# A fused two-layer kernel: the shared feed-forward opens with three units of one chunk, and its first weights are loaded inside attention's last step

## The chip, the core and the metric

The kernel runs on one core of a Trainium2 chip, as one program written engine by engine: TensorE (PE) does matmuls and transpositions, VectorE (DVE), ScalarE (ACT) and GpSimd (POOL) do the elementwise work, and SyncE (SP) issues most of the DMAs. Semaphores alone order the engines against one another; within an engine, instructions run in the order in which they are written. The metric is the device time of one execution in microseconds. About 1% is what a measurement of this kernel can tell from no change.

## What is computed

The input `x` has 2 batches of 1024 tokens with 256 features. The reference makes two passes of attention and feed-forward, with a residual after each:

```python
x = x + attn_a(layernorm(x))      # 16 heads of 16, one shared key/value head, causal
x = x + ffn(layernorm(x))
x = x + attn_b(layernorm(x))      # 16 heads of 16, ALiBi bias, causal
x = x + ffn(layernorm(x))

def ffn(x):                       # the same weights in both layers
    shared = silu(x @ sw1.T) * (x @ sw2.T) @ sw3.T          # 1024 hidden features
    scores = sigmoid(x @ router_w.T)                        # 8 experts
    top = top_k(scores + expert_bias, 2); w = scores[top] / sum(scores[top])
    routed = sum over the 2 experts of w * expert(x)        # 128 hidden features each
    return shared + routed
```

All products are in float32 accuracy: an operand is split into a high and a low part, and a product is three matmuls (high x high, low x high, high x low).

## The kernel before

**Names.** The 2048 tokens form 16 tiles of 128 and 4 chunks of 512 (`c`). Attention of a layer runs in 8 steps (`STEPS`), 4 per batch, each for 4 heads. A step has 12 pieces of keys and queries (`QUADS`); the first piece of each key tile `kt` (0 to 7) has a causal block, which POOL masks (`mask_exponentials`). The shared feed-forward is cut into 8 units of 128 hidden features, each 384 KB of weights, and 32 items (`e`), an item being one unit on one chunk: `up` (12 matmuls), `gate`/silu on ACT, the product `hf` on DVE, its high part `hh` on ACT, its low part `hl` on DVE, `down` (12 smaller matmuls). The unit weights lie in a ring of slots (`RING` = 3) and are split into high and low parts: the first three units by POOL (`split_unit`), the others by ACT and DVE.

**End of attention.** A step gives for each half of the queries (part 0, part 1) unnormalised sums in `ou`. SP gathers the row sums (`gather_sums`), DVE inverts them (`invert`), SP writes the inverses out and spreads them (`spread_inverses`), and POOL multiplies (`divide`), behind the masks of key tiles 2 and 6 of the next step (`DIVIDE_BEHIND`). The last step has no next step: DVE divides (`divide_last`). Of the output projection, tiles 0 to 7 (batch 0) run inside the last step; tiles 8 to 11 need part 0 of the last step, tiles 12 to 15 part 1.

**The junction (`between`).** Each chunk is projected and added to the residual `xs` (`add_projection`), its statistics are taken (`stats`), POOL computes the reciprocal root (`rstds`), DVE normalises into `xn`, PE transposes, ACT and DVE take the high and low parts (`x_hi`, `lows`). PE then multiplies the chunk with the router (`route`), ACT applies the sigmoid, PE transposes the scores. Before the change PE runs here: transpose chunk 0, projections 8 and 9, transpose chunk 1, projections 10 and 11, `up` of item 0, the router on chunks 0 and 1, transpose chunk 2, projections 12 to 15, the router on chunk 2, transpose chunk 3, the router on chunk 3, `up` of item 1, the scores. Only then comes the item loop, one `up` ahead of one `down`.

**The routing on DVE.** Choosing experts and finding source rows takes eight stages of `route` and six of `find`, all on DVE, put behind the items by tables (`ROUTE_BEHIND`, `FIND_BEHIND`); they also need two small products on PE (`count_ranks`, `find_sources`). The expert weights (8 of 384 KB) are split by POOL (6, right after the units) and by ACT and DVE (2, `EXPERT_BEHIND`). After 16 items the routed part begins on PE.

**Order.** Everything is written out by hand per engine; no scheduler changes it. The functions below carry the line numbers of the profile.

## Time and profile before

| | |
|---|---|
| time, median of 3 runs | 1179.17 us (1173.26 to 1179.83) |
| profiled execution | 1175.77 us, span 1173.9 us, mean granted TensorE clock 0.956 |
| busy share of the span | PE 89%, DVE 67%, ACT 50%, POOL 34% |
| layer 0, from the first transposition of the junction to the first matmul of the routed part (317.87 to 441.48 us) | 123.61 us, PE busy 97.65, mean clock 0.89 |
| layer 1, the same stretch (903.79 to 1028.22 us) | 124.43 us, PE busy 99.22, mean clock 0.88 |

The span runs from the first to the last instruction; the execution's own time is 1.9 us longer. A row of a timeline gives the start, the duration, the engine, the source line, the tile written and the tiles read, and in brackets how long the engine had been idle and who released it. The granted clock is a share of full speed: 1.00 is 2.4 GHz and 0.50 is 1.2 GHz.

### The profile page before, as it was taken

The page shows a single profiled execution, that of the slowest core. Times are in us where ns is not written, and L with a number is a line of the kernel's source. Part 1 is how long each engine was busy: PE and PEld are TensorE (multiplying, and loading weights), DVE is VectorE, ACT ScalarE, POOL GpSimd, SP SyncE. Part 2 cuts the span into 40 slices and gives each one's busy share as a digit, 9 for nine tenths or more (in the row PEclk, how much of TensorE's full clock was granted, in tenths as well). Part 3 has the DMA queues.
Part 4 walks back from the last instruction along what each step waited for, and adds up shares of the span by engine and source line. Part 5 has one row for each costly group of instructions (what it writes and reads, how often), then busy time and mean ns, then how long its engine had stood idle before and what let it go on. Part 6 is the DMA issues. An engine that isn't in the chain of part 4 may idle for free. (4 is left out here: it accounts for less than half of the span.)

```text
span 1173.9 us, 20111 instructions
## 1 busy us (share of the span) xinstructions
PE 1039.8 (89%) x6848; PEld 657.9 (56%) x6848; DVE 781.9 (67%) x1592; ACT 587.5 (50%) x1256; POOL 398.3 (34%) x422
## 2 busy tenths in 40 slices
PE   4699999999877898999887999999997688989998
PEld 3433343333356687888765343344333566878876
DVE  7897888884355744438688987787843657444375
ACT  6326777777512334533353376766775123345332
POOL 3403532323335205434653002321232442054361
PEclk9869999999978999999999899999999779999999
DMA  4540111110043124533259322332100421245343
GB/s 133 148 74 21 39 39 39 39 26 12 7 131 121 50 69 138 146 109 90 68 138 193 61 53 62 65 68 54 43 12 9 155 86 54 63 140 145 109 125 103
DMA packets 65380, 94.99 MB, mean 81 GB/s; under 512 B 20575, under 2 KB 49183, under 8 KB 62929
## 3 DMA queue, kind: packets, MB, share of 16 engines
q1 hardware_dynamic: 44549, 52.28, 17.2%
q10 hardware_dynamic: 13820, 22.54, 7.0%
q0 software_dynamic: 6912, 18.88, 6.0%
q8 instruction: 58, 0.95, 0.4%
q14 instruction: 41, 0.34, 0.1%
HBM read 66.33 MB, written 26.67 MB: 79 GB/s over the span
## 5 line engine op out<-in xcount | busy, mean ns | idle before, releaser
L1173 ACT ACTIVATE pt<-st_ps 128x512 f32<-128x512 f32 (+3 forms) x768 | 327.4, 494 | 189.2 <-PE st_ps L823 114.4
L823 PE MATMUL st_ps<-qs,ks 99*128 99x512 bf16 (+7 forms) x768 | 242.9, 330 | 9.9 <-ACT pt L1173 7.0
L1396 DVE TENSOR_REDUCE mab<-su_ps 128x1 f32<-128x512 f32 (+2 forms) x288 | 181.3, 660 | 30.0 <-PE su_ps L803 19.9
L594 POOL TENSOR_SCALAR_AFFINE_SELECT pt<-pt 128x512 f32<-128x512 f32 x112 | 71.2, 636 | 355.9 <-ACT pt L1173 355.9
L841 PE MATMUL o_ps<-pt,vp 128*32 128x512 f32 (+3 forms) x1536 | 163.6, 498 | 1.9 <-POOL pt L594 1.1
L799 PE MATMUL su_ps<-ks,qs 96*128 96x512 bf16 (+5 forms) x448 | 159.0, 370 | 3.2 <-DVE mab L1396 1.8
L823 PEld LDWEIGHTS st_ps<-qs,ks 99*128 99x128 bf16 (+1 forms) x768 | 73.3, 98 | 116.0 <-ACT pt L1173 65.5
L657 POOL DMA_INDIRECT rows_in<-rows,source x80 | 77.7, 971 | 171.6 <-PE st_ps L1008 84.1
L1197 ACT CAST hh<-hf 128x512 fp32r<-128x512 f32 x64 | 39.7, 620 | 157.0 <-DVE hf L1593 146.9
L175 PE MATMUL st_ps<-xt_h,wu 128*128 128x512 f32 x256 | 103.0, 403 | 8.2 <-DVE xt_l L1321 3.7
L176 PE MATMUL st_ps<-xt_h,wu 128*128 128x512 f32 x256 | 101.6, 397 | 0.0
L177 PE MATMUL st_ps<-xt_l,wu 128*128 128x512 f32 x256 | 100.8, 394 | 0.0
L1396 DVE TENSOR_REDUCE mab<-st_ps 128x1 f32<-128x512 f32 (+1 forms) x144 | 95.3, 662 | 8.0 <-PE st_ps L803 8.0
L799 PEld LDWEIGHTS su_ps<-ks,qs 96*128 96x128 bf16 (+1 forms) x448 | 44.8, 100 | 93.5 <-DVE mab L1396 53.3
L799 PE MATMUL st_ps<-ks,qs 102*128 102x128 bf16 (+7 forms) x320 | 89.1, 314 | 7.8 <-DMA qs<-q_parts 4.4
L667 POOL DMA_INDIRECT back<-outs,pos x64 | 64.6, 1010 | 79.2 <-DMA outs<-rows_out 46.0
L1396 DVE TENSOR_REDUCE mc<-su_ps 128x1 f32<-128x512 f32 (+2 forms) x112 | 70.9, 648 | 25.8 <-PE su_ps L803 24.5
L1593 DVE TENSOR_TENSOR hf<-st_ps,sg 128x512 f32<-128x512 f32 x64 | 43.9, 686 | 47.8 <-PE st_ps L177 38.9
L1597 DVE TENSOR_TENSOR hl<-hf,hh 128x512 fp32r<-128x512 f32 x64 | 45.7, 714 | 42.5 <-ACT hh L1197 41.9
L975 PE MATMUL su_ps<-wu,hh 128*128 128x256 f32 x256 | 55.8, 300 | 18.7 <-DVE hl L1597 18.7
L1693 DVE TENSOR_TENSOR rx_l<-st_ps,rx_h 128x512 fp32r<-128x512 f32 x40 | 27.4, 690 | 56.0 <-ACT rx_h L1204 46.9
L803 PE MATMUL su_ps<-cstb 128*128 128x128 bf16 x272 | 61.4, 233 | 0.0
(223 smaller groups left out, 2107.7 us busy)
## 6 DMA issues: line engine op xcount, KB each, us to landing
wu_raw<-w_units_dram SPq DMA_DIRECT2D x32, 384.0 KB
outs<-rows_out ACTq DMA_DIRECT2D x40, 256.0 KB
qs<-q_parts ACTq DMA_DIRECT2D x60, 128.0 KB
q_parts<-hml SPq DMA_DIRECT2D x16, 384.0 KB, 3.4
wexp_raw<-w_units_dram SPq DMA_DIRECT2D x16, 384.0 KB, 5.9
qs<-q_parts SPq DMA_DIRECT2D x36, 128.0 KB
inv<-inverses SPq DMA_DIRECT2D x128, 32.0 KB, 1.8
rows<-xn SPq DMA_DIRECT2D x8, 512.0 KB, 4.6
```

Of the source, the lines that this page charges most:

```text
L175: pe.matmul(out, lh, rh, start=n == 0, stop=False)
L176: pe.matmul(out, ll, rh, start=False, stop=False)
L177: last = pe.matmul(out, lh, rl, start=False, stop=n == len(terms) - 1)
L594: pool.affine_select(block, block, [[0, 4], [1, P]], ALU.is_ge, 0.0, base=0, channel_multiplier=-1).then_inc(masked, 1)
L657: pool.indirect_dma_start(rows_in[:, n % RPAIRS, a, :], None, rows, bass.IndirectOffsetOnAxis(ap=source[:, 2 * i + a:2 * i + a + 1], axis= ...
L667: pool.indirect_dma_start(back[:, n % GBUFS, :], None, outs, bass.IndirectOffsetOnAxis(ap=pos[:, j, t:t + 1], axis=0)).then_inc(back_in[n ...
L799: last = pe.matmul(out_b[:, c0:c0 + width], qs[0:rows, s % SBANKS, j0 + a, P * qt:P * qt + P], key_stack(l, s)(j0 + a)[0:rows, CH * half:C ...
L803: last = pe.matmul(out_b[:, c0 + width - P:c0 + width], identb, mask_q, start=False, stop=True)
L823: last = pe.matmul(bank[KM_BANKS[n % len(KM_BANKS)]][:, lo - CH * part:hi - CH * part], key_stack(l, s)(j)[0:rows, P * kt:P * kt + P], qs[ ...
L841: last = pe.matmul(o_ps[32 * j:32 * j + 32, lo:hi], vp[:, QT * b + kt, 4 * g + j if l else 4 * (g % 2), :], pt[:, kt % 2, j, lo:hi], start ...
L1173: act.activation(pt[:, kt % 2, j, lo:hi], bank[KM_BANKS[i % len(KM_BANKS)]][:, lo - CH * part:hi - CH * part], ACT.Exp, scale=1 / np.sqrt( ...
L1396: dve.tensor_reduce(to, bank[SU_BANKS[n % len(SU_BANKS)]][:, 0:share * width].rearrange("p (j k) -> p j k", j=share), AX.X, ALU.max).then_ ...
```

## The change

Seven things are edited together, the same in both layers:

1. The order of items: `ITEMS` puts units 0 to 2 on chunk 0 first, then units 0 to 2 on chunk 1, then units 3 to 7 on both, and chunks 2 and 3 as before. The ring has 4 slots (`RING`), in the places `PLACE`; the buffers behind it move up by 6 KB. A unit beyond the fourth is loaded when `released` says that the slot's last item is done.
2. Units 0 and 1 are loaded while steps 6 and 7 run (`attention` on SP) and split by POOL inside step 7 (`last_step`), behind the masks of key tiles 0 and 2. Units 2 and 3 are loaded after the last inverses; POOL splits unit 2 before the roots of chunks 2 and 3, and unit 3 after them.
3. The roots of chunks 0 and 1 are computed inside step 7, behind key tiles 3 and 4.
4. `gather_sums` of part 1 and its inverses no longer have the three unit loads, nor the wait for the last scores, in front of them.
5. `DIVIDE_BEHIND` is (2, 4) in place of (2, 6); in step 7 the two divisions stand behind key tiles 1 and 3.
6. The junction is reordered on PE, ACT and DVE; items 0, 1 and 2 are computed inside it (`gate`, `high`, `hidden` in `between`). The transpositions of chunks 2 and 3 use other PSUM banks, and the four score transpositions and copies become one each. ACT switches between the sigmoid and the silu twice more per layer.
7. The tables `ROUTE_BEHIND` and `FIND_BEHIND` move by two items; route stages 0 and 1 stand right behind the scores. POOL now splits four units, not three, so ACT and DVE split one less per layer.

```diff
-RING = 3
+RING = 4
-ROOTS_AT = 3
+PLACE = (3, 0, 1, 2)
-ROUTE_BEHIND = {0: (0, 1), 1: (2, 3), 2: (4, 5), 6: (6,), 7: (7,)}
-FIND_BEHIND = {3: (0, 1), 4: (2, 3), 5: (4, 5)}
+ITEMS = [(u, 0) for u in range(3)] + [(u, 1) for u in range(3)] + [(u, c) for u in range(3, SHARED) for c in (0, 1)] + \
+        [(u, c) for u in range(SHARED) for c in (2, 3)]
+OPENING = 3
+ROUTE_BEHIND = {2: (0, 1), 3: (2, 3), 4: (4, 5), 8: (6,), 9: (7,)}
+FIND_BEHIND = {5: (0, 1), 6: (2, 3), 7: (4, 5)}
-INVERT_AT, DIVIDE_BEHIND = (6, 27), (2, 6)
+INVERT_AT, DIVIDE_BEHIND = (6, 27), (2, 4)
...
                         gather_sums(S - 1, 1)
+                    if s == STEPS - 1:
+                        sp.wait_ge(st_ready, PIECES * S)
+                        load_unit(l, 1)
                     if s:
                         spread_inverses(S - 1, 1)
                     gather_sums(S, 0)
+                    if s == STEPS - 2:
+                        load_unit(l, 0)
                     if s + 1 < STEPS:
                         send_maxima(l, s + 1)
                 S = step_no(l, STEPS - 1)
                 spread_inverses(S, 0)
-                sp.wait_ge(st_ready, PIECES * STEPS * (l + 1))
-                for n in range(RING):
-                    load_unit(l, n)
                 gather_sums(S, 1)
                 spread_inverses(S, 1)
+                sp.wait_ge(st_ready, PIECES * STEPS * (l + 1))
+                load_unit(l, 2)
+                load_unit(l, 3)
...
+            def last_step(l, kt):
+                if kt == 0:
+                    split_unit(l, 0)
+                if kt == 1:
+                    divide(l, STEPS - 2, 0)
+                if kt == 2:
+                    split_unit(l, 1)
+                if kt == 3:
+                    divide(l, STEPS - 2, 1)
+                    rstds(2 * l + 1, 0, 1)
+                if kt == 4:
+                    rstds(2 * l + 1, 1, 2)
...
             def feed_forward(f):
-                rstds(2 * f + 1, 1, 2)
-                split_unit(f, 0)
-                split_unit(f, 1)
-                rstds(2 * f + 1, 2)
                 split_unit(f, 2)
+                rstds(2 * f + 1, 2, 4)
+                split_unit(f, 3)
...
-                for c in range(2):
-                    transpose_chunk(p, c)
-                    output_projection(l, QT + 2 * c)
-                    output_projection(l, QT + 2 * c + 1)
-                up(l, 0)
+                transpose_chunk(p, 0)
+                transpose_chunk(p, 1)
+                for tt in range(QT, QT + HALF):
+                    output_projection(l, tt)
                 route(l, 0)
                 route(l, 1)
-                transpose_chunk(p, 2)
+                up(l, 0)
+                up(l, 1)
                 for tt in range(QT + HALF, TT):
                     output_projection(l, tt)
+                down(l, 0)
+                pe.wait_ge(fc_added, TT // 2 * (l + 1))
+                transpose_chunk(p, 2)
+                down(l, 1)
+                up(l, 2)
+                transpose_chunk(p, 3)
                 route(l, 2)
-                transpose_chunk(p, 3)
+                down(l, 2)
                 route(l, 3)
-                up(l, 1)
-                for c in range(NCH):
-                    transpose_scores(l, c)
+                up(l, 3)
+                transpose_scores(l)
...
-                for e in range(2, 2 * SHARED):
-                    if e == 3:
+                for e in range(OPENING + 1, 2 * SHARED):
+                    if e == 5:
                         count_ranks(f)
-                    if e == 7:
+                    if e == 9:
                         find_sources(f)
                     up(f, e)
-                    if e == 2:
-                        down(f, 0)
                     down(f, e - 1)
...
+                x_hi(p, 0)
+                x_hi(p, 1)
+                route(l, 0, 2)
+                gate(l, 0)
+                high(l, 0)
+                gate(l, 1)
+                high(l, 1)
+                x_hi(p, 2)
+                gate(l, 2)
+                high(l, 2)
+                x_hi(p, 3)
+                route(l, 2, NCH)
...
                 stats(p, 0)
-                normalise(p, 0)
                 add_projection(l, 2)
                 add_projection(l, 3)
                 stats(p, 1)
+                normalise(p, 0)
+                invert(step_no(l, STEPS - 1), 0)
                 normalise(p, 1)
-                invert(step_no(l, STEPS - 1), 0)
                 divide_last(l, 0)
                 lows(p, 0)
-                add_projection(l, 4)
                 invert(step_no(l, STEPS - 1), 1)
                 lows(p, 1)
+                add_projection(l, 4)
                 add_projection(l, 5)
                 stats(p, 2)
+                divide_last(l, 1)
+                hidden(l, 0)
                 normalise(p, 2)
-                divide_last(l, 1)
+                hidden(l, 1)
                 add_projection(l, 6)
                 add_projection(l, 7)
                 stats(p, 3)
                 lows(p, 2)
                 normalise(p, 3)
+                hidden(l, 2)
                 lows(p, 3)
```

**How the instructions move.** SP, end of layer 0's attention, from the maxima of step 7 on: `sums<-ou` is a `gather_sums`, `inverses<-sums` and `inv<-inverses` a `spread_inverses`, `wu_raw` a unit load. Before:

```order
L455 DMA sums<-ou 128x1x16
L450 DMA qs<-nmx 1x32x128 x3
L460 DMA inverses<-sums 128x16
L466 DMA inv<-inverses 16x512 x4
L455 DMA sums<-ou 128x1x16
L460 DMA inverses<-sums 128x16
L466 DMA inv<-inverses 16x512 x4
L455 DMA sums<-ou 128x1x16
L460 DMA inverses<-sums 128x16
L466 DMA inv<-inverses 16x512 x4
L518 DMA wu_raw<-w_units_dram 128x768 x3
L455 DMA sums<-ou 128x1x16
```

and now:

```order
L464 DMA sums<-ou 128x1x16
L532 DMA wu_raw<-w_units_dram 128x768
L459 DMA qs<-nmx 1x32x128 x3
L469 DMA inverses<-sums 128x16
L475 DMA inv<-inverses 16x512 x4
L464 DMA sums<-ou 128x1x16
L532 DMA wu_raw<-w_units_dram 128x768
L469 DMA inverses<-sums 128x16
L475 DMA inv<-inverses 16x512 x4
L464 DMA sums<-ou 128x1x16
L469 DMA inverses<-sums 128x16
L475 DMA inv<-inverses 16x512 x4
```

Unit 0 now goes out ahead of the maxima of step 7, unit 1 ahead of the inverses of step 6's second half, and the last two gathers follow with no unit load between them.

DVE, layer 0's junction, from the last inversion of attention to chunk 0's low parts: `xs` is an added projection, `st` and `mv` the statistics, `xn` a normalised chunk, `sums` an inversion, `ou` and `ot` the last division, `xt_l` a low part. Before:

```order
L1302 BN_STATS st<-xs 128x6 x4
L1305 BN_AGGR mv<-st 128x2 x4
L1313 TENSOR_SCALAR xn<-xs,mv,rstd 128x256 x4
L1455 TENSOR_TENSOR xs<-su_ps,xs 128x512 x2
L1302 BN_STATS st<-xs 128x6 x4
L1305 BN_AGGR mv<-st 128x2 x4
L1313 TENSOR_SCALAR xn<-xs,mv,rstd 128x256 x4
L1418 RECIPROCAL sums<-sums 128x16
L1427 TENSOR_TENSOR ou<-ou,inv 128x512
L1429 TENSOR_TENSOR ot<-ot,ou 128x512
L1321 TENSOR_TENSOR xt_l<-st_ps,xt_h 128x512 x2
```

and now:

```order
L1345 BN_STATS st<-xs 128x6 x4
L1348 BN_AGGR mv<-st 128x2 x4
L1498 TENSOR_TENSOR xs<-su_ps,xs 128x512 x2
L1345 BN_STATS st<-xs 128x6 x4
L1348 BN_AGGR mv<-st 128x2 x4
L1356 TENSOR_SCALAR xn<-xs,mv,rstd 128x256 x4
L1461 RECIPROCAL sums<-sums 128x16
L1356 TENSOR_SCALAR xn<-xs,mv,rstd 128x256 x4
L1470 TENSOR_TENSOR ou<-ou,inv 128x512
L1472 TENSOR_TENSOR ot<-ot,ou 128x512
L1364 TENSOR_TENSOR xt_l<-st_ps,xt_h 128x512 x2
```

The inversion stands ahead of the second normalisation, no longer behind it.

POOL, layer 0, from the mask of key tile 4 of step 7 on: `pt` is a mask, `ve` and `rstd` a chunk's root, `wu` a unit split, `wexp` an expert split. Before:

```order
L594 AFFINE_SELECT pt<-pt 128x4x128 x3
L609 TENSOR_TENSOR ot<-ou,inv 128x512
L594 AFFINE_SELECT pt<-pt 128x4x128
L568 TENSOR_SCALAR ve<-mv 128x4
L570 TENSOR_TENSOR rstd<-ve,mhalf 128x4
L634 CAST wu<-wu_raw 128x768
L636 TENSOR_TENSOR wu<-wu_raw,wu 128x768
L634 CAST wu<-wu_raw 128x768
L636 TENSOR_TENSOR wu<-wu_raw,wu 128x768
```

and now:

```order
L603 AFFINE_SELECT pt<-pt 128x4x128
L577 TENSOR_SCALAR ve<-mv 128x4
L579 TENSOR_TENSOR rstd<-ve,mhalf 128x4
L603 AFFINE_SELECT pt<-pt 128x4x128 x3
L657 CAST wu<-wu_raw 128x768
L659 TENSOR_TENSOR wu<-wu_raw,wu 128x768
L577 TENSOR_SCALAR ve<-mv 128x4
L579 TENSOR_TENSOR rstd<-ve,mhalf 128x4
L577 TENSOR_SCALAR ve<-mv 128x4
L579 TENSOR_TENSOR rstd<-ve,mhalf 128x4
```

The root of chunk 1 moves from behind the last mask to behind key tile 4; one unit split, not two, stands between the masks and chunk 2's root, and the experts' splits still follow the last unit.

## Rows read from the trace of the kernel before

**Rows 1.** Windows, junction to routed part: span, busy of each engine (count), PEclk, DMA.

```profile
317.87:441.48 123.61, 97.65 (x528) 81.75 (x525) 73.72 (x190) 34.95 (x56) 36.38 (x31) 0.89 0.27 88
903.79:1028.22 124.43, 99.22 (x528) 82.70 (x525) 74.20 (x190) 35.05 (x56) 35.07 (x31) 0.88 0.28 85
```

**Rows 2.** Waits of PE in layer 0's stretch: us in total, times, longest.

```profile
PE su_ps L975 <- DVE hl L1597: 9.3, 4, 4.5
```

**Rows 3.** Timeline of PE: start, us, engine, line, tiles, count, idle before.

```profile
287.63 0.85 PE L823 MATMUL st_ps<-qs,ks 99*128 99x512 bf16 x3
...
317.52 0.42 PE L841 MATMUL o_ps<-pt,vp 128*32 128x128 f32 x8 [0.53 <-POOL pt L594]
...
326.33 3.78 PE L887 MATMUL su_ps<-wfc,ot 128*128 128x256 f32 x8 [7.37 <-DVE ot L1429]
...
338.57 1.05 PE L720 MATMUL st_ps<-cst,xn 128*128 128x128 f32 x8
339.84 3.72 PE L887 MATMUL su_ps<-wfc,ot 128*128 128x256 f32 x16 [0.23 <-DVE ot L1429]
...
371.50 0.39 PE L975 MATMUL su_ps<-wu,hh 128*128 128x256 f32 x1 [4.49 <-DVE hl L1597]
...
396.29 0.58 PE L975 MATMUL su_ps<-wu,hh 128*128 128x256 f32 x1 [2.60 <-DVE hl L1597]
...
429.20 0.28 PE L975 MATMUL o_ps<-wu,hh 128*128 128x256 f32 x1
...
430.63 0.40 PE L175 MATMUL st_ps<-xt_h,wu 128*128 128x512 f32 x1
...
433.38 0.28 PE L975 MATMUL su_ps<-wu,hh 128*128 128x256 f32 x1
```

**Rows 4.** Chain of waits, layer 1's junction: start, us, what.

```profile
934.08 5.51 DVE xn L1313 x4
```

**Rows 5.** Timeline of DVE, layer 0's junction and routing.

```profile
318.83 1.38 DVE L1313 TENSOR_SCALAR xn<-xs,mv,rstd 128x256 f32<-128x256 f32 x4 [8.07 <-POOL rstd L570]
...
347.49 3.44 DVE L1313 TENSOR_SCALAR xn<-xs,mv,rstd 128x256 f32<-128x256 f32 x4 [0.30 <-POOL rstd L570]
...
365.05 0.91 DVE L1505 TENSOR_TENSOR sel<-sc,ebb 128x128 f32<-128x128 f32 x1
```

**Rows 6.** Timeline of SP: steps 6 and 7 of layer 0, then step 1 of layer 1.

```profile
281.23 1.84 SPq L450 DMA_DIRECT2D qs<-nmx  x3
...
291.61 0.60 SPq L455 DMA_DIRECT2D sums<-ou  x1
293.80 0.33 SPq L460 DMA_DIRECT2D inverses<-sums  x1
...
310.49 0.60 SPq L455 DMA_DIRECT2D sums<-ou  x1
320.40 0.33 SPq L460 DMA_DIRECT2D inverses<-sums  x1
...
708.57 1.69 SPq L466 DMA_DIRECT2D inv<-inverses  x4
```

**Rows 7.** Timeline of POOL: two unit splits of layer 0, a mask of layer 1.

```profile
326.95 0.82 POOL L634 CAST wu<-wu_raw 128x768 fp32r<-128x768 f32 x1 [8.16 <-DMA wu_raw<-w_units_dram]
...
329.61 0.82 POOL L634 CAST wu<-wu_raw 128x768 fp32r<-128x768 f32 x1
...
713.30 0.64 POOL L594 TENSOR_SCALAR_AFFINE_SELECT pt<-pt 128x512 f32<-128x512 f32 x1 [4.58 <-ACT pt L1173]
```

**Rows 8.** Timeline of ACT, layer 0: the switch from sigmoid to silu.

```profile
357.92 1.28 ACT L1192 ACT_TABLE_LOAD   x1
359.21 0.60 ACT L1192 ACTIVATE sg<-st_ps 128x512 f32<-128x512 f32 x1
```

**Rows 9.** Windows, layer 0, 5 us and 15 us long: busy of each engine, PEclk.

```profile
350.00:355.00 5.00, 2.62 (x10) 2.12 (x11) 2.31 (x5) 1.65 (x3) 3.82 (x5) 0.50 0.98 332
425.00:440.00 15.00, 14.21 (x86) 12.51 (x84) 6.57 (x10) 5.75 (x9) 0.00 (x0) 1.00 0.18 54
```

More of the change, by code:

```diff
@@ L373, in unit_turn, with unit_of, released @@
         def unit_turn(f, n):
-            return divmod(2 * SHARED * f + n, RING)
-        def place(e):
-            pair, r = divmod(e, 2 * SHARED)
-            return r // 2, 2 * pair + r % 2
+            turn, r = divmod(2 * SHARED * f + n, RING)
+            return turn, PLACE[r]
+        def unit_of(e):
+            u, c = ITEMS[e]
+            return SHARED * (c // 2) + u
+        def released(n):
+            return max(e for e in range(FS) if unit_of(e) == n) + 1
         def outs_count(n):
@@ L539, in feed_forward @@
                     load_expert(e)
-                for n in range(RING, SHARED):
-                    load_unit(f, n)
-                load_unit(f, SHARED)
-                load_unit(f, SHARED + 1)
-                load_unit(f, SHARED + 2)
-                for n in range(SHARED + RING, 2 * SHARED):
+                for n in range(RING, 2 * SHARED):
                     load_unit(f, n)
@@ L714, in transpose_chunk @@
                     pe.wait_ge(h_done, FS - 5 + c)
+                if p % 2 and c == 3:
+                    pe.wait_ge(h_done, FS * (p // 2) + 2)
                 for k in range(KE):
@@ L902, in route, with transpose_scores @@
                                                 for k in range(KE)]).then_inc(rt_done, 1)
-            def transpose_scores(f, c):
-                pe.wait_ge(sig_done, NCH * f + c + 1)
-                for t in range(TC):
-                    last = pe.transpose(bank[4 + c][:, NEXP * t:NEXP * t + NEXP], sg8[:, c, P * t:P * t + P], ident[0:NEXP, 0:NEXP])
+            def transpose_scores(f):
+                pe.wait_ge(sig_done, NCH * (f + 1))
+                for t in range(TT):
+                    last = pe.transpose(bank[6][:, NEXP * t:NEXP * t + NEXP], sg8[:, t // TC, P * (t % TC):P * (t % TC) + P], ident[0:NEXP, 0:NEXP])
                 last.then_inc(rtt_done, 1)
@@ L989, in find_sources @@
                 pe.wait_ge(find_step, FIND * f + 8)
-                wait(pe, h_done, FS * f + 6)
+                wait(pe, h_done, FS * f + 8)
                 for n in range(2 * TT):
@@ L1262, in feed_forward @@
             def feed_forward(f):
-                for e in range(2 * SHARED):
+                for e in range(OPENING, 2 * SHARED):
                     unit_item(f, e)
@@ L1281, in _ @@
                 attention(l)
-                for c in range(3):
-                    x_hi(2 * l + 1, c)
-                route(l, 0, 2)
-                x_hi(2 * l + 1, 3)
-                route(l, 2, NCH)
+                between(l)
                 feed_forward(l)
@@ L1482, in between @@
                 normalise(p, 3)
+                hidden(l, 2)
                 lows(p, 3)
-                for c in range(NCH):
-                    dve.wait_ge(rtt_done, NCH * l + c + 1)
-                    dve.tensor_copy(sc[:, TC * c:TC * c + TC, :], bank[4 + c][:, 0:TC * NEXP].rearrange("p (t e) -> p t e", e=NEXP)).then_inc(rt_used, 1)
+                dve.wait_ge(rtt_done, l + 1)
+                dve.tensor_copy(sc[:, :, :].rearrange("p t e -> p (t e)"), bank[6][:, 0:TT * NEXP]).then_inc(rt_used, 1)
+                for stage in ROUTE_BEHIND[2]:
+                    route(l, stage)
             def route(f, stage):
@@ L1716, in feed_forward @@
             def feed_forward(f):
-                for e in range(2 * SHARED):
+                for e in range(OPENING, 2 * SHARED):
                     unit_item(f, e)
```

69 lines of the change are left out of this document (38 added, 31 removed).

## The prediction

> **What bounds the kernel now.** I read the windows first, to find where PE, the busiest engine, is not kept busy; then the waits of PE, for who releases it; then the timelines, for why the releaser was late. The windows show the stretch from the last attention product to the routed part: 123.61 us in layer 0 with PE busy 97.65, 124.43 us in layer 1 with PE busy 99.22 [rows 1]. Inside them a short window shows PE at half its clock while it is busy 2.62 of 5 us; later, in steady work, the clock is full [rows 9]. The change acts almost wholly in these two stretches, so the question is how much of them is work.
>
> At full clock an item is 4.18 us: one `down` starts at 429.20 and the next at 433.38, and the `up` between them takes 430.63 to 433.38, 2.75 us, which leaves 1.43 for the `down` [rows 3]. Sixteen items are 66.9 us. Four transposed chunks at 1.05 us are 4.2; two projected chunks are one row of 3.72 us at 339.84, twice [rows 3], 7.4; the router is half an `up` per chunk, 1.38, four times 5.5. Scores, ranks and sources are some 3.1 us by my estimate (about two `down`s' worth); they stand on both sides. Together 87.1 us. So **lost** are 123.6 - 87.1 = 36.5 us in layer 0 and 124.4 - 87.1 = 37.3 in layer 1: idle time (26.0 and 25.2) and the half clock around it.
>
> Where it goes: 7.37 us before the first late projection, for DVE's last division; four waits for a `down`'s low part, 9.3 us in all [rows 2], 4.49 of them behind the first routing stages and 2.60 behind a `find` stage [rows 3]; the rest, about 9 us, in small waits at the junction on chunks 2 and 3.
>
> **The sum, part by part.** Time 0 is the end of attention, 317.87 in layer 0, when the first transposition starts.
>
> *The first wait (edits 3, 4, 6).* Row sums were gathered at 310.49, but the inverses were sent only at 320.40 [rows 6], because DVE's inversion stood behind a normalisation that waited 8.07 us for POOL's root of chunk 1 until 318.83 [rows 5]. From sending to the projection's start took 326.33 - 320.40 = 5.93 us [rows 3, 6]. Now the root comes behind key tile 4 and the inversion ahead of the second normalisation. A gather and its inversion take 293.80 - 291.61 = 2.19 us where nothing is in front [rows 6], so the inverses go out near 312.7 and the projection may start near 318.6. PE is then still transposing (two chunks, until 320.0). The 7.4 us and the half clock after them go; what is late next is in the next paragraph but one.
>
> *PE's work to the third item.* Counted from 0: two transpositions 2.1, projections of chunk 2 to 5.8, router 0 and 1 to 8.6, `up` 0 and 1 to 14.1, projections of chunk 3 to 17.8, `down` 0 to 19.2, chunk 2 transposed to 20.3, `down` 1 to 21.7, `up` 2 to 24.5. The division for part 1 must be done by 14.1: its sums are gathered at about 0.9 and need 2.2 + 5.9 us, so 9.0, or some 2 more as DVE is busy: covered. Unit 2 must be split before chunk 2's root; loaded after the last inverses at about 7, split by about 13, it lets chunk 2 be normalised by 17 and is needed at 19.2: covered with 2 us to spare. If that cover went, each microsecond would be one on PE.
>
> *Chunk 3's normalisation.* Before, it started at 347.49, 3.9 us after the last projection (339.84 + 3.72) [rows 3, 5]. Now that is 17.8 + 3.9 = 21.7. Undisturbed it lasts 1.38 us [rows 5] and is over before 24.5. But it took 3.44 us in layer 0 and 5.51 in layer 1 while POOL split units and experts [rows 4, 5], and POOL now starts unit 3's split on the same root. By these ends it is over at 25.2 or 27.2: a wait of 0.7 to 2.7 us; I take 1.8, and 0.5 for a slower clock behind it.
> By the Trainium skill's "SBUF — State Buffer" (section "SBUF: two separate sides") a DVE operation in a two-port mode, or with two SBUF inputs against a reading GpSimd, blocks for the other's whole instruction. The trace agrees: 3.44 and 5.51 against 1.38.
> The low parts of items 2 and 3 and the routing's first sum also meet the splits (that sum took 0.91 us beside them [rows 5]): between 0 and 1.5 each; I take 1.0 in all.
>
> *Routing.* From the routing's start at 365.05 to the `down` behind it at 371.50 are 6.45 us [rows 3, 5]; with 0.3 for the copy of the scores, 6.75, and PE covers 2.75 with `up` 4: a wait of **4.0**. It was 4.5. The routing itself isn't shortened; it only starts earlier. The other low-part waits, 9.3 - 4.5 = 4.8 us, come over two items later, as do some 1.6 us around ranks and sources; expert 6's low part, which now stands behind the heaviest route stages, adds between 0 and a whole split by POOL, 2.66 [rows 7]; I take 0.9, since DVE makes only one of the split's two parts: **7.3**. After waits of 4.49 and 2.60 us a `down` ran at about twice its steps (0.58 against 0.28 [rows 3]): 1.3 to 1.4 us each, twice, **2.7**.
>
> *ACT's two more table switches.* A load is 1.28 us and the silu starts right behind it at 359.21 [rows 8]. The first switch to silu lies under router 1 and `up` 0, the second under `up` 3: cost 0; if the cover went, at most 2.6 per layer.
> By the Trainium skill's "ScalarE: Activation LUTs" ("What ACT_TABLE_LOAD costs") a switch costs about 2.66 us with its drain, so two more would be 5.3 per layer; here the row shows no drain.
>
> *SP and POOL in steps 6 and 7 (edits 1, 2, 5).* Unit 0's load goes ahead of step 7's maxima, sent from 281.23 to 283.07; step 7 starts at 287.63 [rows 3, 6]. The 4.5 us between must now hold their own landing and the time behind one load of 384 KB: 0 as I take it, at the worst 1.5. Each early split is 329.61 - 326.95 = 2.66 us [rows 7] and stands behind masks some 5 us apart: 0. The division behind key tile 4 finds its inverses: the tightest step spreads them at 708.57 to 710.26 and masks tile 4 at 713.30 [rows 6, 7]: 0, at the worst 0.5 a step. The division no longer stands before the last mask, for which PE waited 0.53 us [rows 3]: 0.5 less per layer. Ring, places and banks cost nothing: the loads after the fourth unit keep their lag behind the items that free them.
>
> **Sum.** Lost after, per layer: 1.8 + 0.5 + 1.0 + 4.0 + 7.3 + 2.7 = 17.3, and 1.0 for small slips between engines: 18.3. Gain: 36.5 - 18.3 = 18.2 and 37.3 - 18.3 = 19.0, with 2 x 0.5: **38.2 us**. The profiled execution took 1175.8, so 1137.6, called **1138**. It stands 3.4 below the median of the three runs, 1179.17, so against that median the same gain gives 1141; both lie in the range. At the best ends (no blocking, no half clock) 13 are lost: 1127. At the worst (2.7 for the normalisation, 4 for the blocked parts, 1.5 on SP and 2 elsewhere) 27: 1156.
>
> **Rivals.**
> 1. *DVE is blocked throughout by POOL.* After chunk 3's root POOL splits unit 3 and six experts, 7 x 2.66 = 18.6 us. If every operation of DVE that can be blocked (four normalisations, the low parts of items 2 and 3, the routing's sum) waits out most of one such pair, about 1.8 us each, it costs 12.6, of which 3.3 are counted: 9.3 per layer more, **1157**. For: layer 1's 5.51. Against: layer 0's 3.44. By the Trainium skill's "SBUF — State Buffer" (same section) this is the rule at its hardest.
> 2. *The change doesn't remove the first wait*: the root, the inversion or the division before it still comes late. Then 7.4 us and about 2 of half clock stay per layer: 38.2 - 18.8 = 19.4 gained, **1156**. Against: each step of its chain has rows that leave 1.4 us.
> 3. *Slower: the clock.* If the new order breaks PE's work into pieces between waits so that it stays at half clock, as in the window at 350 us [rows 9], then the 57 us of work from time 0 to the end of the routing take nearly twice as long, some 45 us more per layer: **1228**. It decides from about 20 us of work at half clock per layer more than I count, where the gain is gone. For: that window. Against: PE now has work without a wait of over 2 us from 0 to 24.5.
>
> **How the numbers follow.** About 1% is what a measurement of this kernel can tell from no change. The forecast has 0.64 (1127 to 1147), rival 1 with its milder forms 0.20 (1147 to 1167), rival 2 0.07, rival 3 with its milder forms 0.09, of which half stop within 1% of before. Faster by over 1% (below 1167): 0.90; within 1%: 0.05; slower: 0.05. The range that leaves out 2 in 10 is 1127 to 1158.
>
> **What would show it.** Right: the junction stretch near 105 us in both layers; no wait of PE for `ot` over 1 us; the wait behind the first routing stages near 4 us; chunk 3's normalisation at 3 to 6 us; attention's steps 6 and 7 as long as before. Wrong: POOL waiting for a unit inside step 7, a step 7 that starts late, PE waiting for chunk 2's normalisation, or a clock below 0.9 in the stretch.

## The result, and the profile after

The changed kernel takes 1143.72 us (median of 8 runs, 1140.91 to 1148.66) against 1177.95 us for the kernel before beside it (8 runs): ratio 0.9722, 95% interval 0.9697 to 0.9747. It is 34.2 us faster; forecast were 38.2, and the range of 1127 to 1158 holds the time. The profiled execution took 1145.17 us, 30.6 less than that of before.

The windows of the two junction stretches in the changed kernel (columns as in [rows 1], which show the same stretches before):

```profile
core 0: us, PE busy (x) PEld busy (x) DVE busy (x) ACT busy (x) POOL busy (x), PEclk, DMA share, GB/s
318.44:422.53 104.09, 92.64 (x529) 79.01 (x525) 70.06 (x181) 36.74 (x57) 32.12 (x28) 0.95 0.31 99
885.63:992.80 107.17, 92.74 (x528) 78.79 (x525) 72.04 (x181) 36.86 (x57) 32.88 (x28) 0.95 0.30 94
```

They are 19.5 and 17.3 us shorter, 36.8 in all, against 18.2 and 19.0 forecast. The span fell by only 30.9, so the rest of the program was 5.9 us longer in this pair of profiles. A later section shows two profiles of the kernel before whose rests differ by 9.0 us, so this pair doesn't show a loss by the change there.

The timeline of PE in layer 0, from the last attention product on (start, us, engine, line, operation; in brackets the idle time before it and its releaser):

```profile
318.08 0.43 PE L864 MATMUL o_ps<-pt,vp 128*32 128x128 f32 x8 [0.50 <-POOL pt L603]
318.44 1.97 PE L743 MATMUL st_ps<-cst,xn 128*128 128x128 f32 x16
320.25 3.62 PE L910 MATMUL su_ps<-wfc,ot 128*128 128x256 f32 x16
...
343.14 1.09 PE L743 MATMUL st_ps<-cst,xn 128*128 128x128 f32 x8 [1.10 <-DVE xn L1356]
...
346.60 0.39 PE L1004 MATMUL o_ps<-wu,hh 128*128 128x256 f32 x1 [0.95 <-DVE hl L1644]
...
360.51 0.38 PE L1004 MATMUL su_ps<-wu,hh 128*128 128x256 f32 x1 [4.03 <-DVE hl L1644]
...
363.98 0.77 PE L178 MATMUL st_ps<-xt_h,wu 128*128 128x512 f32 x1 [0.67 <-DVE filled L1573]
...
385.46 0.44 PE L1004 MATMUL su_ps<-wu,hh 128*128 128x256 f32 x1 [2.60 <-DVE hl L1644]
```

The wait of 7.37 us [rows 3] is gone: the late projections at 320.25 follow the two transpositions without a pause. The first wait of PE now comes 24 us behind attention, for chunk 3's normalisation; the largest is the 4.03 behind the first routing stages. In layer 1 the same places read:

```profile
904.88 1.09 PE L743 MATMUL su_ps<-cst,xn 128*128 128x128 f32 x8 [0.71 <-DVE xs L1498]
...
913.58 1.09 PE L743 MATMUL st_ps<-cst,xn 128*128 128x128 f32 x8 [3.44 <-DVE xn L1356]
...
931.08 0.39 PE L1004 MATMUL su_ps<-wu,hh 128*128 128x256 f32 x1 [3.85 <-DVE hl L1644]
```

The timeline of DVE shows why, with the inversion in its new place and the two third normalisations:

```profile
312.98 0.25 DVE L1461 RECIPROCAL sums<-sums 128x16 f32<-128x16 f32 x1 [0.57 <-DMA sums<-ou]
...
339.62 3.47 DVE L1356 TENSOR_SCALAR xn<-xs,mv,rstd 128x256 f32<-128x256 f32 x4 [0.25 <-POOL rstd L579]
...
900.27 1.38 DVE L1356 TENSOR_SCALAR xn<-xs,mv,rstd 128x256 f32<-128x256 f32 x4 [1.26 <-POOL rstd L579]
...
908.01 5.51 DVE L1356 TENSOR_SCALAR xn<-xs,mv,rstd 128x256 f32<-128x256 f32 x4 [0.30 <-POOL rstd L579]
```

The inversion waits for its own sums alone. Chunk 3's normalisation takes 3.47 us in layer 0 and 5.51 in layer 1, where chunk 2's takes 1.38.

### The profile page after: what moved, and what is told of

Same layout as the page of the kernel before. It is cut to its first block and busy times, and to the rows that moved or that the text cites. A ratio compares the mean times of both kernels' runs of the same rounds, so it can differ in the third digit from the quotient of the medians.

```text
span 1143.0 us, 20106 instructions
## 1 busy us (share of the span) xinstructions
PE 1030.5 (90%) x6848; PEld 653.7 (57%) x6848; DVE 790.3 (69%) x1584; ACT 591.2 (52%) x1258; POOL 404.9 (35%) x426
## 3 DMA queue, kind: packets, MB, share of 16 engines
q1 hardware_dynamic: 44549, 52.28, 17.4%
## 5 line engine op out<-in xcount | busy, mean ns | idle before, releaser
L603 POOL TENSOR_SCALAR_AFFINE_SELECT pt<-pt 128x512 f32<-128x512 f32 x112 | 71.1, 635 | 342.8 <-ACT pt L1200 342.8
L1219 ACT ACTIVATE sg<-st_ps 128x512 f32<-128x512 f32 x64 | 38.1, 596 | 49.4 <-PE st_ps L180 34.5
```

The source lines that it names most:

```text
L603: pool.affine_select(block, block, [[0, 4], [1, P]], ALU.is_ge, 0.0, base=0, channel_multiplier=-1).then_inc(masked, 1)
```

## The experiments

The kernel before, run beside the groups of experiments, had medians of 1177.95, 1185.54, 1181.38, 1178.98 and 1181.22 us, so kernels of different groups are compared by the stretches of their profiles first (the rest is the span less both stretches). The kernel before and the changed kernel have two profiles each, all others one. The two of the changed kernel differ by 1.9 us in layer 1's stretch, so a smaller difference between two kernels decides nothing.

| kernel | us | ratio to before, 95% interval | stretches of layers 0, 1 | rest |
|---|---|---|---|---|
| before, first and second profile | | | 123.61, 124.43 and 123.75, 124.62 | 925.9 and 934.9 |
| changed, first profile | 1143.72 | 0.9722 (0.9697 to 0.9747) | 104.09, 107.17 | 931.7 |
| after_again (changed) | 1145.68 | 0.9700 (0.9648 to 0.9751) | 103.97, 109.02 | 931.7 |
| late_root | 1163.13 | 0.9794 (0.9764 to 0.9824) | 113.85, 114.77 | 934.9 |
| early_alone | 1164.85 | 0.9816 (0.9784 to 0.9848) | 109.76, 115.70 | 937.4 |
| late_units | 1144.25 | 0.9689 (0.9637 to 0.9741) | 103.54, 107.92 | 932.4 |
| splits_late | 1148.20 | 0.9675 (0.9643 to 0.9707) | 104.74, 105.20 | 935.9 |
| route_spread | 1136.69 | 0.9589 (0.9543 to 0.9634) | 98.43, 101.80 | 935.0 |
| spread_late | 1131.10 | 0.9566 (0.9510 to 0.9622) | 97.93, 97.98 | 933.4 |
| spread_even | 1132.45 | 0.9592 (0.9567 to 0.9617) | 95.11, 95.35 | 941.1 |
| spread_mid | 1117.57 | 0.9480 (0.9455 to 0.9504) | 94.33, 94.55 | 926.6 |
| plain_back (sums of other rows) | 1131.37 | 0.9584 (0.9562 to 0.9606) | 106.94, 107.59 | 915.1 |

### The early root, taken out and put in alone

```diff
 (late_root, on the changed kernel)
-                if kt == 4:
-                    rstds(2 * l + 1, 1, 2)
             def feed_forward(f):
+                rstds(2 * f + 1, 1, 2)
                 split_unit(f, 2)
...
-                invert(step_no(l, STEPS - 1), 0)
                 normalise(p, 1)
+                invert(step_no(l, STEPS - 1), 0)
```

> The changed kernel with its early root and inversion undone: the root of chunk 1 stands behind the last mask again, and the inversion of the last sums behind chunk 1's normalisation; items, loads and divisions stay as changed. Theory A (the first wait of 7.37 us was DVE's, and the early root removed it): the root ends near 319.3, the inverses go out near 320.6, and the late projections start 5.9 us later, near 326.5 in layer 0 instead of 320.25. That is 6 us per layer and 1 to 2 of slower clock behind the wait: 1143.7 + 12 to 16 = 1156 to 1160 us. Theory B (the gain comes from three items and two early units in the stretch, and the wait would have found cover): at most 2 us per layer, 1144 to 1148 us.

The early_alone kernel makes the reverse edit in the kernel before: root of chunk 1 behind key tile 4, inversion ahead of the second normalisation, nothing else.

> The kernel before with nothing but the early root of chunk 1 (behind key tile 4 of the last step) and the inversion ahead of the second normalisation; loads, splits and the order of the items stay as before. Theory A (the two halves of the change need each other): the wait of 7.37 us at the late projections goes, but the first item now comes to PE near 326 while its unit is split only near 329.6, so that a wait of 3 to 4 us for the split takes its place: 4 to 6 us gained per layer, 1178 - 8 to 12 = 1166 to 1170 us. Theory B (the wait alone is the matter): 7.4 and about 2 of half clock per layer, 1159 to 1161 us. Theory C (the change is all in the order of the items): 1176 to 1178 us.

Taking the early root out costs 9.8 and 7.6 us of stretch, 17.4 in all: theory A's wait, a little above its 12 to 16. PE's timeline in layer 0 of late_root:

```profile
320.48 1.93 PE L742 MATMUL st_ps<-cst,xn 128*128 128x128 f32 x8 [1.30 <-DVE xn L1355]
326.56 5.80 PE L909 MATMUL su_ps<-wfc,ot 128*128 128x256 f32 x16 [4.14 <-DVE ot L1471]
```

The projection starts at 326.56, as theory A had it (326.5), and then takes 5.80 us in place of 3.62. The granted clock is 0.64 from 326.50 to 332.40, where the changed kernel has 1.00 throughout the first 21.9 us of this stretch: the slower clock behind the wait is dearer than I took it.

Putting it in alone gains 13.9 and 8.7 us of stretch, 22.6, more than theory A (8 to 12) and a little more than B allowed (17 to 19). Theory A's wait for the unit's split did not come. SP's and POOL's timelines in early_alone say why:

```profile
316.12 1.30 SPq L518 DMA_DIRECT2D wu_raw<-w_units_dram  x3
```

```profile
319.43 0.82 POOL L636 CAST wu<-wu_raw 128x768 fp32r<-128x768 f32 x1 [2.29 <-DMA wu_raw<-w_units_dram]
```

The units are loaded at 316.12, since the inverses ahead of them in SP's order go out at 312.34 and no longer at 320.40 [rows 6]; unit 0's split ends at 322.2, ahead of its first matmul at 322.71. My 329.6 came from a split that itself was late for the cause that the edit removes. The rest of the change, mainly the order of the items, is late_root against before: 9.8 and 9.7 us. What it covers are PE's waits at chunks 2 and 3, which in layer 0 of the kernel before read:

```profile
347.33 0.47 PE L175 MATMUL su_ps<-xt_h,rt_h 128*128 128x512 f32 x1 [3.76 <-DVE xt_l L1321]
350.98 1.97 PE L720 MATMUL st_ps<-cst,xn 128*128 128x128 f32 x8 [1.30 <-DVE xn L1313]
354.35 0.80 PE L175 MATMUL su_ps<-xt_h,rt_h 128*128 128x512 f32 x1 [1.40 <-DVE xt_l L1321]
```

Of these 6.5 us late_root has one wait of 0.96 left (in layer 1, 3.03 of 8.9). The halves sum to 23.6 and 18.4, both together give 19.5 and 17.3: neither gain needs the other, and in layer 0 they overlap by 4.1 us.

### The early loads, taken out

```diff
-                        load_unit(l, 1)          (in the last step)
-                        load_unit(l, 0)          (in the step before)
                 spread_inverses(S, 0)
+                sp.wait_ge(st_ready, PIECES * STEPS * (l + 1))
+                for n in range(3):
+                    load_unit(l, n)
                 gather_sums(S, 1)
...
-                    split_unit(l, 0)             (behind the masks of key tiles 0 and 2)
-                    split_unit(l, 1)
             def feed_forward(f):
+                split_unit(f, 0)
+                split_unit(f, 1)
                 split_unit(f, 2)
```

> The changed kernel with its early units undone: units 0 to 2 are loaded behind the last step's first inverses, ahead of the gathering of its second sums, and split behind the last mask, unit 3 loaded behind the last inverses; the rest stays. Theory A (the early loads and splits are what lets the first items stand where they stand): the first item's matmuls come 8.6 us behind the end of attention, unit 0 is split only 7 to 9 behind it and unit 1 another 2.7 later, and the second sums come late behind three loads: 2 to 5 us more per layer, stretches of 106 to 109 and 109 to 112. Theory B (their cover is more than enough, the early loads buy nothing): within 1 us per layer, and chunk 2's normalisation in layer 1 loses its wait of 1.26 us for POOL's root, since unit 2 is then loaded earlier than now.

Theory B: 103.5 and 107.9 us, the same as the changed kernel beside it (104.0 and 109.0), and 1144.25 against 1145.68 us. Unit 0 is loaded by 320.08 and split by 322.8, and its first matmul starts at 326.30. DVE's wait of 1.26 us for chunk 2's root in layer 1 is gone, as theory B says, and PE's of 0.71 with it. So edit 2, which brings two units into the last step, buys nothing that these runs can measure, and costs nothing either; the same holds here for edit 4, since the second sums stand behind three loads again. Edit 5, the places of the divisions, stays in this kernel, and no run takes it out alone. (The order of the items with four slots, edit 1, is another matter: it is what late_root keeps.)

### The splits held

```diff
                 rstds(2 * f + 1, 2, 4)
+                pool.wait_ge(xtl_done, KE * (NCH * (2 * f + 1) + NCH))
                 split_unit(f, 3)
```

> The changed kernel with POOL's split of unit 3 and of the experts held until chunk 3's low part is done, so that no split runs beside chunk 3's normalisation. Theory A (the normalisation is slow because POOL's splits block it): it takes 1.4 to 1.8 us in both layers instead of 3.47 and 5.51, and item 2's low part 0.7 instead of 2.17; PE's waits for chunk 3 (1.10 and 3.44 us) and for item 2's low part (0.95) go: 2 us less in layer 0 and 3.5 in layer 1, 1137 to 1139 us. Theory B (it is slow by itself or through other engines): durations and time stay, 1143 to 1145 us. Theory C (the splits then block the routing's operations instead): the normalisation is short, the wait behind the first routing stages grows from 4.0 to 5 or more, and the time stays within 2 us of 1143.7.

Chunk 3's normalisation takes 1.38 us in both layers, as theory A says, and PE's waits for it go. Layer 1 gains 2.0 to 3.8 us (against the two profiles of the changed kernel); layer 0 gains nothing, as theory C says. DVE and POOL in layer 0:

```profile
339.19 1.38 DVE L1357 TENSOR_SCALAR xn<-xs,mv,rstd 128x256 f32<-128x256 f32 x4 [0.30 <-POOL rstd L579]
...
356.79 1.80 DVE L1564 CAST idf<-idx 128x32 f32<-128x32 uint32 x1
358.63 0.84 DVE L1566 TENSOR_TENSOR eq<-steps_in,idf 128x128 f32<-128x128 f32 x1
...
359.71 1.85 DVE L1569 TENSOR_TENSOR chosen<-eq,eq 128x128 f32<-128x128 f32 x1
```

```profile
356.41 2.15 POOL L669 TENSOR_TENSOR wexp_l<-wexp_raw,wexp_h 128x768 fp32r<-128x768 f32 x1
...
359.40 1.93 POOL L669 TENSOR_TENSOR wexp_l<-wexp_raw,wexp_h 128x768 fp32r<-128x768 f32 x1
```

Operations that take 0.17 and 0.38 us elsewhere last until POOL's subtraction ends (358.56 and 361.33), and PE waits 1.76 us for `chosen` (2.69 in layer 1). The wait behind the first routing stages fell from 4.03 only to 3.51, since the routing starts when PE has the scores. By the Trainium skill's "SBUF — State Buffer" (section "SBUF: two separate sides") a DVE operation in a two-port mode, or with two SBUF inputs against a reading GpSimd, and the GpSimd instruction exclude each other: the one that starts first holds the shared ports for its whole instruction. The trace agrees for `chosen`, which has two inputs: 1.85 us beside a subtraction of 1.93. The cast to `idf`, with 1.80 beside 2.15, has one input, and no run here shows in which mode it ran.

### The routing spread

```diff
-ROUTE_BEHIND = {2: (0, 1), 3: (2, 3), 4: (4, 5), 8: (6,), 9: (7,)}
-FIND_BEHIND = {5: (0, 1), 6: (2, 3), 7: (4, 5)}
+ROUTE_BEHIND = {3: (0,), 4: (1,), 5: (2, 3), 6: (4, 5), 10: (6,), 11: (7,)}     (route_spread, spread_late)
+FIND_BEHIND = {7: (0, 1), 8: (2, 3), 9: (4, 5)}
...
+ROUTE_BEHIND = {3: (0,), 4: (1,), 7: (2, 3), 8: (4,), 9: (5,), 14: (6,), 15: (7,)}     (spread_even)
+FIND_BEHIND = {10: (0, 1), 11: (2,), 12: (3,), 13: (4, 5)}
...
+ROUTE_BEHIND = {3: (0,), 4: (1,), 5: (2, 3), 6: (4,), 7: (5,), 12: (6,), 14: (7,)}     (spread_mid)
+FIND_BEHIND = {8: (0, 1), 9: (2,), 10: (3,), 11: (4, 5)}
```

The ranks and the search on PE move along (ahead of items 7 and 11, 9 and 15, 7 and 13); spread_late, spread_even and spread_mid also hold the splits, and compute chunk 2's root ahead of unit 2's split. The low parts of experts 6 and 7, 0.95 us of DVE each, move too (`EXPERT_BEHIND`): from behind items 4 and 6 to 12 and 14, in spread_even 5 and 6, in spread_mid 13 and 14. No run moves the routing without them.

> The changed kernel with the routing's stages spread over more items: stage 0 behind item 3, 1 behind 4, ranks and stages 2 and 3 behind 5, 4 and 5 behind 6, the search for sources behind items 7 to 9 and its products ahead of item 11, both experts' low parts behind items 12 and 14. Theory A (the 4.0 us wait is the routing packed in one place on DVE, with items of 4.18 us that have room for 2 us more each): waits of 4.0 and 2.6 us fall under 1 each and the slower clock behind them goes: 5 to 8 us less per layer, 1128 to 1134 us. Theory B (DVE's work in sum is the bound): the waits are only spread, 0 to 2 us less per layer, 1140 to 1144 us. Theory C (the sources are found 8 us later, and the fetched rows come late to the routed part): slower, 1146 us or more.

> The changed kernel with the routing's stages spread (as in the run before), POOL's split of unit 3 and of the experts held until chunk 3's low part is done, and chunk 2's root ahead of unit 2's split. Theory A (the two limits are separate: DVE's packed routing, and POOL's splits against chunk 3's normalisation): the gains add, stretches of 96 and 98 us, 10 to 14 us less than the changed kernel on the same chip and 3 to 5 less than the spread routing alone. Theory B (the held splits only block other operations of DVE that PE waits for, as they did with the packed routing, where the ranks came 1.8 and 2.7 us late): within 2 us of the spread routing alone.

> The changed kernel with splits held and chunk 2's root first (as in the run before), and the routing spread further: ranks and stages 2 and 3 behind item 7, when POOL's splits are over, stages 4 and 5 behind items 8 and 9, the search for sources one stage an item behind items 10 to 13, its products ahead of item 15. Theory A (what is left of PE's waits is DVE's work behind single items): waits of 1.58, 1.41 and 1.74 us go, some 4 us less per layer, stretches of 94 us, ratio to before 0.948 to 0.952. Theory B (the sources come too late and the routed part waits for its fetched rows): the last stretch before the routed part is longer, ratio 0.957 or more.

> Between the two spread kernels: splits held and chunk 2's root first, ranks and stages 2 and 3 behind item 5 again, stages 4 and 5 behind items 6 and 7, the search for sources behind items 8 to 11, its products ahead of item 13, so two items later than in the better of the two and two earlier than in the other, whose routed part waited for its rows (75 us instead of 69.6). Theory A (two items are still early enough): the routed part takes 69.6 to 70, the stretches 96 to 97 us, ratio 0.953 to 0.957. Theory B (each item of delay is paid back by the fetch): the routed part takes 71 or more and the ratio is 0.957 to 0.960.

Spreading without holding the splits takes 5.7 and 5.4 us off the stretches, theory A, near the lower end of its 5 to 8. The 4.03 us wait is gone; waits of 1.42 and 1.73 are left, where theory A had less than 1 each. The clock is 1.00 in layer 0's stretch and 0.98 in layer 1's. Windows of the changed kernel first, then of route_spread, around the first routing stages and around the search:

```profile
358.50:368.50 10.00, 7.31 (x27) 6.09 (x28) 6.47 (x22) 3.07 (x5) 1.41 (x1) 0.66 0.12 39
...
378.50:388.50 10.00, 7.40 (x43) 6.47 (x44) 8.49 (x10) 2.21 (x4) 0.00 (x0) 0.86 0.00 0
```

```profile
357.00:367.00 10.00, 9.41 (x55) 7.83 (x54) 7.29 (x59) 2.97 (x5) 2.65 (x2) 1.00 0.25 79
...
377.00:387.00 10.00, 8.88 (x48) 7.21 (x48) 8.78 (x13) 2.01 (x4) 0.00 (x0) 1.00 0.13 40
```

The granted clock is 0.66 and 0.86 of 2.4 GHz in the ten microseconds around the end of the 4.03 and around the 2.60 us wait, and 1.00 where those waits are split up.

In spread_late the two gains add in layer 1 (98.0 against 101.8) and hardly in layer 0 (97.9 against 98.4). In both a wait of 1.58 us for `chosen` comes in beside the splits; what it stands against is 3.45 us removed at chunk 3 in layer 1, and 1.38 and 0.78 in layer 0. That is 4.3 us less in all, theory A's sum in one layer and B in the other. spread_even is a miss of theory A: the stretches fall to 95.1 and 95.4, but the routed part takes 75.2 and 74.7 us where all other kernels take 69.3 to 71.2, and the ratio is 0.9592, B. POOL begins to fetch the rows at 405.85, 7 us before the routed part, in spread_mid at 396.92, 14 us before it. That the late fetch is the cause is likely and not shown in full: PE's longest wait there is in layer 0, behind an activation of ACT that itself waits for nothing the profile names:

```profile
423.10 0.39 ACT L1258 ACTIVATE rsg<-st_ps 128x256 f32<-128x256 f32 x1 [7.97 <-remote]
```

```profile
424.00 0.69 PE L1069 MATMUL o_ps<-cst,rh 128*128 128x128 f32 x2 [3.88 <-DVE rh L1746]
```

In layer 1 the longest is 2.18 us. In both layers the routed part's mean clock is 0.95, where spread_mid has 1.00. spread_mid keeps the routed part at 69.9 and 69.3 and has the shortest stretches, below the 96 to 97 of its theory A:

```profile
316.98:411.31 94.33, 89.60 (x529) 76.58 (x526) 69.70 (x181) 36.66 (x57) 35.29 (x28) 0.98 0.34 110
873.41:967.96 94.55, 89.67 (x529) 76.63 (x526) 69.99 (x181) 36.67 (x57) 34.46 (x28) 0.98 0.34 107
```

At 1117.57 us it beats both kernels: 0.9480 of before, where the changed kernel has 0.970 to 0.972 and theory A had 0.953 to 0.957. Of the 27.5 us between the spans of 1115.5 and 1143.0, 22.4 are in the stretches.

### What the rest of the program does

```diff
 (plain_back, on the changed kernel; before_again is the kernel before itself)
-                    pool.indirect_dma_start(back[:, n % GBUFS, :], None, outs, ...
+                    pool.dma_start(back[:, n % GBUFS, :], outs[P * n:P * n + P, :]).then_inc(back_in[n % GBUFS], 16)
```

The plain_back kernel leaves out the choice of rows: it fetches them back in order, so its sums are of other rows.

> The changed kernel itself, for the runs beside it on the same chip. If the first result holds: ratio 0.970 to 0.975 to the kernel before, junction stretches of 104 and 107 us. If what the first profile lost outside the stretches (4.5 us in the last stage of layer 1, with a wait of 7.84 us of ScalarE) is of the program, the last stage takes 150 us again and shows that wait; if it is of that execution, it takes 146 to 148.

> The kernel before itself, for a second profile of it. The changed kernel's two profiles have 150.2 and 149.4 us behind the junction of layer 1, the first profile of before 145.7. Theory A (the changed kernel loses some 4 us there): before shows 145 to 146 again. Theory B (the stage varies from execution to execution, and the first profile of before was a short one): it shows 148 or more. The junction stretches are 123 to 125 us in either case.

> The changed kernel with the rows of the experts' outputs fetched back by plain transfers of the same size in order, instead of by index (the sums are then of other rows). In the last stage of layer 1 every profile so far shows ScalarE or VectorE waiting 5 to 18 us in all, up to 7.8 at once, for nothing that the profile names, while the fetches by index run and a packet of the queue named instruction passes in the same microseconds; the sixteen items there took 71.1 to 77.2 us for the same work. Theory A (those waits come from the fetches by index beside the loading of instructions): they fall under 3 us in all and the sixteen items take 70 to 71 us, ratio 0.962 to 0.968. Theory B (they come from elsewhere): waits and items as in the changed kernel, 73 to 77 us, ratio near 0.97.

The last stage, from the routed part of layer 1 to the end, took 145.7 us in the first profile of before, 150.2 and 149.4 in those of the changed kernel, and 150.7 in the second of before:

```profile
1032.56:1183.30 150.74, 132.86 (x866) 118.16 (x864) 75.08 (x138) 60.19 (x118) 63.12 (x64) 0.97 0.42 121
```

So before_again shows theory B: the stage varies, the first profile of before was a short one there, and the 4.5 us need no loss by the change. What varies is ACT's and DVE's waits that no releaser explains (the profile writes "remote"). The changed kernel's second profile has the one of 7.8 us again, but at another item, and the second profile of before has one of 7.10:

```profile
1135.42 0.60 ACT L1192 ACTIVATE sg<-st_ps 128x512 f32<-128x512 f32 x1 [7.10 <-remote]
```

plain_back shows what they hang on: with plain transfers of the same bytes back, its whole span has three such groups of waits left, none over 1.3 us at once:

```profile
POOL rows_in L680 <- remote: 2.5, 2, 1.3
ACT rx_h L1249 <- remote: 1.1, 1, 1.1
ACT rh_h L1262 <- remote: 1.0, 1, 1.0
```

Its last sixteen items take 67.8 us, where the other profiles have 71.1 to 77.2 and sixteen undisturbed items are 66.9; the rest of the program is 16.6 us shorter, and the ratio is 0.9584 against 0.970. Theory A's first half, and by more than it said: without the fetch back by index the waits go. By what way it holds ACT and DVE up is not shown: the plain transfers also read the rows in order and occupy POOL for less time (three issues in 1.73 us, where one by index takes 0.95). The second half, the loading of instructions, is not borne out: one packet of each of the two queues named instruction passes in the wait of 7.84 us, but none in those of 7.81 and 7.10. In the routed part, whose rows are still fetched by index in plain_back, no such wait came there, but one of 7.97 us came in spread_even.

## Why the prediction was right, and where not

**The first wait** went in both layers as the sum has it, in layer 0 through the chain named: sums gathered at 311.09, inverted at 312.98, inverses sent from 313.26 (forecast near 312.7), projection straight behind the transpositions. The two halves tried apart show that both mechanisms of the forecast, the wait and the cover for chunks 2 and 3, are there with about the same weight: 22.6 and 19.4 us. **What would show it** came out: stretches of 104 to 109 us, no wait for `ot`, 4.03 and 3.85 behind the first routing stages, chunk 3's normalisation at 3.47 and 5.51, and step 7 of layer 0 takes 30.2 us as before. A trace of one wrong sign showed in layer 1: POOL's root waited behind unit 2's split, and DVE lost 1.26 us for it. Chunk 2 was still normalised at 16.0, ahead of the 17 of the forecast; PE's wait of 0.71 was for chunk 3's added projections, which stand behind it on DVE and to which the sum gave no term of its own.

**The sum, term by term**, in us lost per layer beyond 87.1 of work, from the waits and windows above:

| term | forecast | layer 0 | layer 1 |
|---|---|---|---|
| at chunks 2 and 3: normalisation, blocked parts, added projections | 1.8 + 1.0 | 1.10 + 0.95 | 0.71 + 3.44 |
| behind the first routing stages | 4.0 | 4.03 | 3.85 |
| the other waits | 7.3 | 5.4 | 6.4 |
| slower clock, and slips (what is left) | 0.5 + 2.7 + 1.0 | 5.5 | 5.7 |
| sum | 18.3 | 17.0 | 20.1 |

Four steps were off.

1. *The last mask* (0.5 per layer): nothing came. POOL's mask now waits for ACT's exponential, not for a division, and PE still waits 0.50 us, most of the mask's own 0.63:

```profile
317.40 0.63 POOL L603 TENSOR_SCALAR_AFFINE_SELECT pt<-pt 128x512 f32<-128x512 f32 x1 [1.16 <-ACT pt L1200]
```

I read the division into the 0.53 of [rows 3] because it stood in front.

2. *Chunk 3's normalisation in layer 1*: 3.44 us, above my end of 2.7. The duration was the upper one I had (5.51), the start 22.4 us behind attention, not 21.7. Averaged with layer 0 (1.10) it is 2.3 against the 1.8 taken; in layer 1 alone it was nearly twice that.

3. *The other waits* were taken too large by 1.9 and 0.9. The low-part waits carried over at 4.8 came to 3.7 in each layer. The wait behind expert 6's low part, priced at 0.9, was 0.34 and 0.81; in the second profile it was 0.51 and 2.28, so a term of this sum is not known to better than about 1 us.

4. *Clock and slips* were taken too small. In spread_late, where the clock is 1.00 throughout, PE is busy 89.0 us in a stretch, so the work is nearer 89 than my 87.1; against it the changed kernel's 92.64 and 92.74 are 3.7 us of slower clock (I had 3.2), and the remaining 1.9 are work that I had not counted, in place of my 1.0 of slips.

These offset each other within the stretches, 1.3 us more gained than forecast in layer 0 and 1.7 less in layer 1; that their sum comes so near, 36.8 against 37.2, is in part luck. The remaining miss, 38.2 against 30.6 in the profiled pair, lies in the last mask and in the rest of the program, which I took as fixed to 1 us and which varies by 9 (925.9 and 934.9) in two profiles of one kernel. The costs set at nothing held as far as tried: late_units shows it for the loads and splits, and ACT's switches stayed under other work; after the load the silu starts at once:

```profile
350.33 1.28 ACT L1219 ACT_TABLE_LOAD   x1
351.62 0.60 ACT L1219 ACTIVATE sg<-st_ps 128x512 f32<-128x512 f32 x1
```

By the Trainium skill's "ScalarE: Activation LUTs" (section "What ACT_TABLE_LOAD costs") a drain of about 1.38 us belongs to each switch; this trace shows none.

**The rivals.** Rival 1 (DVE blocked throughout) is there as a mechanism, in the third normalisations and in splits_late's 1.80 and 1.85, but not at its price of 12.6 a layer: only what PE waits for counts (2.05 and 4.15 at chunks 2 and 3), and in the changed kernel the routing's start hangs on PE. Rival 2 is what late_root is: 22.4 us less than the kernel before beside it, where I had 19.4. Rival 3 did not come: the granted clock in the stretches is 0.95, where it was 0.89 and 0.88 before.

## What to carry to other kernels

When a releaser is late, look at what stands ahead of it in its own queue: moving one root and one inversion was worth 22.6 us here, and it brought the loads behind them forward without touching them. Small scalar work (routing, ranks, search) belongs one stage to an item, up to the point where its last result is needed: spreading gave 11.0 us of stretch in route_spread, and 22.4 in spread_mid together with the held splits; spread_even, whose last search stands two items later, lost 5 us a layer in the routed part. Price a stretch by its own windows, and take a second profile of the kernel before to see how much the rest varies.

## What the runs showed of the hardware

In twelve profiles GpSimd fetches rows by index, 128 KB each, into the routed part and back, and in each of them ACT or DVE has waits that name no releaser, the longest between 3.9 and 8.0 us. In the one profile with plain transfers back, of the same bytes on the same queue, the longest is 1.1 us, and the rest of the program is 16.6 us shorter than in the changed kernel. The two queues named instruction pass 58 and 41 packets per execution, 58 and 42 in plain_back. By the Trainium skill's "Runtime: NRT & Kernel Launch" (section "Instruction fetch mechanics") an engine fetches its program in 16 KiB blocks over a DMA queue of its own, a cost mostly hidden; with no packet of these queues in the waits of 7.81 and 7.10 us, this loading is not what the long waits have in common.

A DVE operation of 0.17 us on 32 columns lasted 1.80 us beside POOL's subtraction, while sixteen maxima of 8 columns (1.19 us) beside the same kind of subtraction did not stretch. In these rows the price does not go by the operation's size, but by its kind and by what is left of POOL's.
